# Attention between two expert layers: the place of the denominators' inversion in VectorE's stream, and the order of two transfers in the sync engine's

**Trace summary.** The page is one execution under the profiler, slowest core; times in us unless marked ns, Lnnn a source line. Parts: engine busy times, 40 slices in busy tenths (PEclk is TensorE's granted clock), DMA queues, the critical chain, the costliest instruction groups (busy, mean ns, idle before and its releaser), DMA issues.

```text
span 1115.6 us, 20904 instructions
## 1 busy us (share of the span) xinstructions
PE 1032.4 (93%) x6050; PEld 610.6 (55%) x6050; DVE 811.8 (73%) x1795; ACT 536.1 (48%) x1042; POOL 263.4 (24%) x290
## 2 busy tenths in 40 slices
PE   5999999999978988999989999999998899999998
PEld 4778787886643433333333333433333477777776
DVE  5777676766658866767776777776785688888775
ACT  4134544342234755656666665655678533323210
POOL 0112222123114211112211112211133244444211
PEclk9999999999978999989899999988999999999999
DMA  7101110061056523555443455533431011111001
GB/s 239 42 1 58 57 56 28 29 114 56 22 103 104 62 40 45 64 67 67 49 53 45 57 67 68 67 39 43 57 87 50 17 52 39 58 56 56 19 20 38
DMA packets 55034, 63.99 MB, mean 57 GB/s; under 512 B 13776, under 2 KB 37312, under 8 KB 54976
## 3 DMA queue, kind: packets, MB, share of 16 engines
q1 hardware_dynamic: 54384, 62.47, 30.3%
q10 hardware_dynamic: 592, 0.80, 0.2%
HBM read 41.30 MB, written 21.23 MB: 56 GB/s over the span
## 4 chain that ended last, share of the span: by engine, by line
PE 69%; DMA 9%; SPq 8%; DVE 6%; issue 4%; ACT 3%; POOL 1%; DVEq 0%; POOLq 0%; ACTq 0%
PE bank L343 34%; PE bank L1462 9%; PE bank L1292 8%; PE bank L1446 8%; DMA b_den<-b_oev 8%; SPq L1352 3%; PE bank L763 3%; PE bank L1295 2%; SPq L1354 2%; PE bank L335 2%; PE bank L782 2%; ACT b_probs L1425 2%; SPq L1253 2%; DVE b_neg L1319 1%; SPq L1255 1%
## 5 line engine op out<-in xcount | busy, mean ns | idle before, releaser
L1319 DVE TENSOR_REDUCE b_neg<-bank 128x1 f32<-128x512 f32 (+3 forms) x608 | 366.1, 653 | 78.8 <-PE bank L1295 59.9
L1425 ACT ACTIVATE b_probs<-bank 128x512 f32<-128x512 f32 (+1 forms) x608 | 313.6, 577 | 189.1 <-PE bank L1446 187.2
L1292 PE MATMUL bank<-b_ks,b_qs 96*128 96x512 bf16 (+3 forms) x768 | 244.1, 348 | 49.8 <-DVE b_neg L1319 44.0
L1446 PE MATMUL bank<-b_qs,b_ks 99*128 99x512 bf16 (+3 forms) x768 | 230.6, 343 | 2.3 <-ACT b_probs L1425 1.8
L343 PE MATMUL bank<-we,a_xt 128*128 128x512 f32 x768 | 190.4, 401 | 1.6 <-DVE a_acc L979 1.6
L343 PE MATMUL bank<-we,c_xt 128*128 128x512 f32 x768 | 187.9, 399 | 1.9 <-DVE c_acc L979 1.9
L1398 POOL TENSOR_SCALAR_AFFINE_SELECT b_probs<-b_probs 128x512 f32<-128x512 f32 x128 | 82.5, 644 | 428.5 <-ACT b_probs L1425 428.4
L1462 PE MATMUL bank<-b_probs,b_vs 128*32 128x512 f32 (+3 forms) x1536 | 173.3, 524 | 1.2 <-POOL b_probs L1398 1.0
L1446 PEld LDWEIGHTS bank<-b_qs,b_ks 99*128 99x128 bf16 x768 | 67.2, 100 | 170.7 <-ACT b_probs L1425 113.8
L343 PEld LDWEIGHTS bank<-we,c_xt 128*128 128x128 f32 x768 | 141.7, 188 | 33.6 <-DVE c_acc L979 2.5
L343 PEld LDWEIGHTS bank<-we,a_xt 128*128 128x128 f32 x768 | 142.7, 190 | 30.9 <-DVE a_acc L979 1.1
(11 more groups left out here) (134 smaller groups left out, 916.5 us busy)
## 6 DMA issues: line engine op xcount, KB each, us to landing
b_qs<-q_parts SPq DMA_DIRECT2D x96, 128.0 KB, 6.9
b_ks<-k_parts SPq DMA_DIRECT2D x96, 128.0 KB, 7.4
q_parts<-a_part SPq DMA_DIRECT2D x16, 384.0 KB, 2.7
k_parts<-a_part SPq DMA_DIRECT2D x16, 384.0 KB, 2.7
att_num<-b_oev SPq DMA_DIRECT2D x64, 64.0 KB, 7.5
c_num<-att_num SPq DMA_DIRECT2D x8, 512.0 KB
c_rec<-att_rec SPq DMA_DIRECT2D x16, 256.0 KB
out<-xs SPq DMA_DIRECT2D x8, 512.0 KB, 3.1
```

Source lines behind the costliest of these rows:

```text
L1292: last = nc.tensor.matmul(ms[bank][:, a * width:(a + 1) * width], qs[g.u][0:ROWS, c, i * P:(i + 1) * P], ks[g.u][0:ROWS, c, lo:lo + width] ...
L1319: dve.tensor_reduce(dst, ms[bank][:, 0:len(heads) * width].rearrange("p (h w) -> p h w", w=width), AX.X, ALU.max, negate=True).then_inc(mr ...
L1425: act.activation(probs[b % 3][:, heads[0]:heads[0] + hp, 0:width], es[exp_bank(g, unit)][:, 0:hp * width].rearrange("p (h w) -> p h w", w= ...
L1446: last = nc.tensor.matmul(es[exp_bank(g, unit)][:, a * width:(a + 1) * width], ks[g.u][:, c, j * P:(j + 1) * P], qs[g.u][:, c, first_q:fir ...
```

**Old kernel.**

- time, median of 3 runs: 1109.14 us (1102.12 to 1120.14)
- profiled execution, span: 1115.6 us
- PE busy: 1032.4 us, 93%
- DVE busy: 811.8 us, 73%
- ACT busy: 536.1 us, 48%
- chain that ended last: PE / DMA / sync queue: 69% / 9% / 8%
- of it, DMA b_den<-b_oev: 8%
- DVE reciprocal L1502: 16, median 353 ns

**Computes.**

```python
x = x + 0.5 * ffn(layernorm(x))          # router picks 2 of 8 experts for each token
x = x + attn(layernorm(x))               # x: 4 x 1024 tokens x 256, float32
x = x + 0.5 * ffn(layernorm(x))

def attn(target):                        # 16 heads of 16
    q, k, v = split(target @ w_qkv)
    scores = einsum('bhqd,bhkd->bhqk', q, k) / sqrt(16)
    attn = softmax(causal(scores))
    out = einsum('bhqk,bhkd->bhqd', attn, v)
    x = out @ w_proj + b_proj + target
    return layernorm(x) * ln_gamma + ln_beta
```

**Change tried.** VectorE inverts the denominators of g - 1 after the 31st entry of slot g's stream instead of after the 17th (in a shorter stream after the last entry), and now behind, no longer ahead of, the step of the second expert layer that hangs on the same entry. The sync engine sends the maxima of g + 1 ahead of the inverses of g - 1, no longer behind them.

```diff
+INVERT_AT = 30
 ...
             if exists(g + (-1)):
                 store(g + (-1))
             lead_step(lead, g, 0)
+            if exists(g + 1):
+                place_maxima(g + 1)
             if exists(g + (-1)):
                 store_inverse(g + (-1))
-            if exists(g + 1):
-                place_maxima(g + 1)
 ...
             for at, entry in enumerate(stream(g)):
                 max_read(dve, entry, *place(g, at))
-                if at == 16 and exists(g + (-1)):
+                lead_step(lead, g, at)
+                if at == min(INVERT_AT, len(stream(g)) - 1) and exists(g + (-1)):
                     invert(g + (-1))
-                lead_step(lead, g, at)
```

**After the run.** Run time went down by 4.7%.

The changed kernel takes 1058.51 us (median of 4 runs, 1056.90 to 1059.80); the kernel before, run beside it, took 1112.49 us (4 runs, 1102.12 to 1120.14). The ratio is 0.9533, 95% interval 0.9491 to 0.9575. On the 1109.14 us that the prediction started from this is 1057.3 us. The profiled execution has a span of 1058.1 us.

What follows compares the result with a forecast made beforehand. TensorE was taken to bound the attention part, stopped by VectorE's wait: 2.7 + 1.55 = 4.25 us a slot, 55 us over 13 slots, plus about 5 us: 60 off 1109, or 1049, taken as 1051 us; range 1037 to 1070.

Steps and rivals of the forecast that it cites:

- The wait goes wholly: VectorE's reciprocal at the 31st place: reached some 12 us behind the denominators' landing, still 8 us in the shorter slot.
- TensorE is the next limit: Behind the stop TensorE bounds again: slot ends near 28.7 us, VectorE busy 24.07 us, ScalarE 20.35 us.
- Stop and clock, per slot: TensorE in each slot: 2.7 us of stop plus 1.55 us of lost clock, 4.25 us; 55 us for 13 slots.
- the clock term: TensorE's slower clock after the stop: 1.7 us lost in one slot, 1.4 in the next, taken as 1.55 a slot.
- the 5 us: First slot, with its 4.4 us TensorE stop: about 5 us saved, added to the 55 us of 13 slots.
- the sum of 60 us: Whole kernel: 55 us for 13 slots and about 5 us for the first, off 1109 us, giving 1049 us.
- The way to the other side: Next slot's start: maxima come too late, the stop moves there with the same clock loss; 1095 us or more.

**Why the prediction was right, and where its sum was off.**

**The main cause.** The change makes the kernel faster because VectorE no longer waits for the denominators' transfer in the middle of its stream: 3.6 us a slot, which stopped TensorE, the engine that bounds the attention part, for 2.7 us, and in most slots made its clock fall. The proof is the kernel before with the reciprocal left at its old, 17th place and only the wait taken away (it inverted a tile of ones, while the denominators were sent as before to another tile): 1063.6 us, against 1109.9 us before and 1058.5 us with the change, and 28.7 us a slot, against 33.4 before and 28.8 with the change. The new place has no worth but that the data are there when it is reached.

**The wait goes wholly.** Forecast was that the denominators land about 8 us before the new place. The trace after shows no idle time before the reciprocals of the slots, and the 13 slots are 59.5 us shorter in all. With the inversion at the 20th place, where VectorE still waited for them, they had landed at 425.9 us, 5.0 us before the reading of the transposed maxima at 430.9 us; with the change the reciprocal starts 3.4 us after that reading (431.8 against 428.4 us). The margin is thus about 8.5 us, as forecast.

**TensorE is the next limit.** Forecast was a slot of 28.7 us with VectorE busy for 24. It takes 28.80 us, TensorE is busy for nearly all of it, VectorE for 24.3, ScalarE for 20.4. Right.

**Stop and clock, per slot.** Forecast: 2.7 us of stop and 1.55 us of lost clock, 4.25 us. Measured between the two traces: 4.58 us. The stop was right; the clock term came from two neighbouring slots, that of 428 us and the next, whose stretch after the stop is this (its us, PE busy and, third from the end, the granted clock):

```profile
462.30:466.70 4.40, 4.38 (x20) 1.43 (x21) 3.04 (x6) 1.73 (x3) 0.00 (x0) 0.69 0.04 8
```

Over eleven slots of the kernel before the lost clock was nothing in two (31.4 and 31.8 us, granted clock 1.00), some 1.6 us in four (about 33.2 us, 0.95) and some 2.6 us in five (about 34.2 us, 0.90), so 1.8 us in the mean. The Trainium skill, "TensorE: Matmul & The Clock Gate", section "What's actually happening", says that the array's default state is the throttled one and that activity releases it. By that rule a stop may cost clock as well as its own length, and the traces agree: full clock with no stop, 0.90 to 1.00 with one of 2.5 to 3.0 us.

**The first slot was counted twice.** The prediction added 5 us for a fourteenth wait, "with the first slot's". The 13 waits that make up the 47.0 us include the first slot's, and the 35.4 us of TensorE's stops include its 4.4 us. The fourteenth wait is the last inversion, behind the slots, and it is still there after the change. The first and the fourteenth wait of the kernel before, and the fourteenth after:

```profile
394.81 0.35 DVE L1502 RECIPROCAL b_rcp<-b_den 128x32 f32<-128x32 f32 x1 [5.31 <-DMA b_den<-b_oev]
...
887.65 0.35 DVE L1502 RECIPROCAL b_rcp<-b_den 128x32 f32<-128x32 f32 x1 [3.05 <-DMA b_den<-b_oev]
```

```profile
830.14 0.35 DVE L1505 RECIPROCAL b_rcp<-b_den 128x32 f32<-128x32 f32 x1 [3.01 <-DMA b_den<-b_oev]
```

So the 5 us did not exist. That the sum of 60 us comes so near the 59.5 us between the two traces is luck: the 5 us filled the gap that the short clock term left.

**Why 1058.5 and not 1051.** The medians give less than the two traces: by the ratio the gain is 4.67% of 1109.14, or 51.8 us, where the sum was 60 us. Two of its terms are off. The 5 us of the first slot are one. The other is the clock term, which was read from one execution and taken off a median of others. That execution had lost more clock than the usual one. Its span was 1115.6 us at a mean granted clock of 0.956, and thirteen runs of the kernel before went from 1106.1 us (clock 0.972) to 1117.8 us (0.954), with a median of 1109.9 us. The forecast took 13 times 1.55, or 20 us, for the clock. If the stops are the same 35.4 us in every execution, the medians leave about 16 us for it (an estimate: 51.8 less 35.4), while the two traces leave 24 us (59.5 less 35.4). How much clock a stop costs differs from slot to slot and from run to run; what decides it, no run here shows. A kernel with the same stops, in which only the sync engine's order was new, shows the same: 32.9 us a slot at a granted clock of 0.96, where the profile of before has 33.4 us at 0.94, 6.6 us over 13 slots. The range, 1037 to 1070 us, was wide enough for both errors.

**The way to the other side.** The strongest way to a smaller gain, as the prediction had it, was that the maxima, which TensorE needs at the start of the next slot, come too late in the denser stream. With the change as it is they do not: TensorE shows no wait for them. But the margin is thin, about 2.4 us by estimate, and the second part of the change is what guards it. With the inversion at the 31st place and the sync engine's old order, inverses first, the maxima went out behind the inverses' issues, 2.1 us of the sync engine's time that could not start before the late reciprocal; TensorE stopped 1.6 us at the start of each slot, and the kernel took 1081.3 us. The new order with the inversion at its old place took 1113.0 us, no change clear of the noise. The prediction gave the new order one sentence and no price; it is worth 23 us once the inversion is late, and nothing otherwise.

**What to carry to other kernels.**

- Put an instruction that waits for a transfer behind the work that needs no transfer, in an engine that feeds the bottleneck: its wait goes through to the bottleneck as soon as it is longer than the buffers between them. Here 3.6 us of wait cost 2.7 us of stop, and 1.05 us of wait cost 0.25 us.
- When a producer moves late in an in-order stream, see what the queue behind it sends next. If something urgent stands behind the late thing, the order must change as well; here this was 23 of the 51 us.
- Before taking a saving read from one profile off a median time, compare that profile's span with the median, and average what a stop costs in clock over all its occurrences, not over two. Check that a case added for the first or last turn is not in the total already.

**What the runs showed of the hardware that I had not expected.**

- The clock's price of a stop is uneven. Slots of equal work, each with a stop of 2.5 to 3.0 us, lasted 31.4 to 34.3 us, at granted clocks of 1.00 to 0.90. The runs of a kernel with such stops spread with the mean granted clock, ten of them from 1105.6 us (0.971) to 1120.4 us (0.954). With the stops gone, four runs lay within 2.9 us (1056.9 to 1059.8). Stops of 1.6 us, once a slot but at another place of it, left the granted clock at 1.00 from 380 to 745 us.
- A transfer of 4 KB of denominators took a median of 7.3 us from issue to landing, where one of 4 KB of inverses took 1.3 us and one of 8 KB of maxima 1.9 us. The denominators are issued right behind twelve loads of 128 KB, each behind numerators of 64 KB, the others into a queue at rest. The long landing goes with the loads, not with the transfer: the last three groups of the kernel before have none ahead of them, and there the denominators, again each behind its numerators, landed in 1.7 to 3.4 us, against 5.1 to 9.4 us in the thirteen groups before. One group with loads ahead, and one without:

```profile
L1354 SPq DMA_DIRECT2D b_den<-b_oev x4: 507/518/569, 750.5 to 754.1; - x4
DMA to landing us min/median/max: 6.7/7.8/9.1
...
L1354 SPq DMA_DIRECT2D b_den<-b_oev x4: 507/542/597, 848.7 to 852.4; - x4
DMA to landing us min/median/max: 1.7/1.8/1.8
```

In the first of these three groups the reciprocal at the old, 17th place (823.4 us) had no wait before it. The Trainium skill, "DMA: Bandwidth & Descriptors", section "Queues, rings and completion order", says that the increment of a transfer's semaphore lands only after every earlier write of that DMA engine. These durations are in keeping with it. Whether sending the denominators ahead of the loads would take the wait away as well was not run.
